# Row writes in place of adding writes, earlier first tokens, and hidden banks cleared by ScalarE

**Profiler page.** One profiled execution on the slowest core, in us unless ns is written; L12 is line 12 of the kernel. 1 busy time (PEld: TensorE's weight loads), 2 busy tenths in 40 slices (PEclk: granted clock), 3 DMA queues, 4 the chain that ended last, 5 costly groups with the idle time before them and its releaser, 6 DMA issues.

```text
span 216.4 us, 6826 instructions
## 1 busy us (share of the span) xinstructions
PE 187.9 (87%) x2558; PEld 148.2 (68%) x2558; DVE 108.0 (50%) x378; ACT 97.3 (45%) x394; POOL 82.0 (38%) x107
## 2 busy tenths in 40 slices
PE   7799699779989889889575996999999999999935
PEld 5699478356766766758554354888888788889734
DVE  5003545774336376665445860688776435252023
ACT  2004464497876575864213000555554455556300
POOL 8800300085665674966236310003223344324000
PEclk9799889999999999999955599999999999999985
DMA  6980003849999992100111199888988899921432
GB/s 169 387 199 20 0 0 89 157 131 193 200 191 158 400 429 113 39 1 21 37 34 55 41 325 328 275 247 267 280 254 244 263 236 278 260 28 21 82 120 84
DMA packets 20928, 36.01 MB, mean 166 GB/s; under 512 B 2070, under 2 KB 15768, under 8 KB 20384
## 3 DMA queue, kind: packets, MB, share of 16 engines
q1 hardware_dynamic: 18096, 33.17, 53.6%
q0 software_dynamic: 2192, 2.02, 5.7%
q10 hardware_dynamic: 608, 0.40, 0.6%
HBM read 27.43 MB, written 8.12 MB: 164 GB/s over the span
## 4 chain that ended last, share of the span: by engine, by line
PE 56%; issue 12%; DMA 10%; DVE 10%; ACT 6%; POOL 4%; ACTq 1%; another core or an unknown queue 1%; SPq 0%; POOLq 0%; DVEq 0%
PE ps L1403 10%; PE ps L1385 8%; PE ps L1392 5%; PE ps L1269 5%; ACT Eb L673 3%; DMA mid<-slots_in 3%; DMA fT<-in_places 3%; PE ps L1252 3%; PE ps L1204 3%; POOL Eb L562 2%; DMA mid<-sums 2%; PE ps L1361 2%; PE ps L1379 2%; DVE mx L852 2%; PE ps L1176 2%
## 5 line engine op out<-in xcount | busy, mean ns | idle before, releaser
L615 POOL DMA_INDIRECT sums<-mid,slot_row x11 | 18.2, 1655 | 55.1 <-DMA sums<-mid,slot_row 33.8
L772 ACT ACTIVATE mid<-ps,b1s 128x64 f32<-128x64 f32 x156 | 33.4, 356 | 2.0 <-PE ps L1392 2.0
L562 POOL TENSOR_TENSOR Eb<-Eb,rs 128x400 f32<-128x400 f32 (+2 forms) x23 | 20.2, 881 | 36.8 <-DVE rs L879 36.6
L1405 PE MATMUL ps<-vrep,mid 128*64 128x192 f32 x156 | 28.1, 330 | 0.0
L1403 PE MATMUL ps<-early,mid 128*64 x156 | 28.1, 330 | 0.0
L761 ACT ACTIVATE XT<-ps 128x256 f32<-128x256 f32 x13 | 5.0, 385 | 43.3 <-PE ps L1361 43.3
L1403 PEld LDWEIGHTS ps<-early,mid 128*64 128x64 f32 x156 | 20.3, 137 | 4.8 <-issue 2.3
L673 ACT ACTIVATE Eb<-ps,mx 128x100 f32<-128x100 f32 (+1 forms) x60 | 19.8, 346 | 5.9 <-DVE mx L852 3.0
L1385 PEld LDWEIGHTS ps<-XT,early 128*64 128x64 f32 x624 | 21.0, 138 | 1.5 <-issue 0.5
L1385 PE MATMUL ps<-XT,early 128*64 128x64 f32 x624 | 21.4, 222 | 0.3 <-issue 0.2
L852 DVE TENSOR_REDUCE mx<-ps 128x4 f32<-128x400 f32 (+2 forms) x23 | 13.4, 583 | 16.0 <-PE ps L1204 9.7
(11 more groups left out here) (203 smaller groups left out, 376.3 us busy)
## 6 DMA issues: line engine op xcount, KB each, us to landing
early<-in_w SPq DMA_DIRECT2D x26, 576.0 KB, 5.7
early<-in_w SPq DMA_DIRECT2D x4, 1152.0 KB, 14.5
slots_in<-zero SPq DMA_DIRECT2D x1, 3977.0 KB, 26.8
pT<-in_patches SPq DMA_DIRECT2D x6, 392.0 KB, 7.4
mid<-slots_in SPq DMA_DIRECT2D x22, 48.5 KB, 3.8
mid<-sums SPq DMA_DIRECT2D x2, 480.0 KB, 4.8
vrep<-values SPq DMA_DIRECT2D x2, 384.0 KB
wsb<-in_weights SPq DMA_DIRECT2D x1, 720.0 KB
```

The costliest lines, as they stand in the source:

```text
L562: pool.tensor_tensor(e, e, rs[0:m, i % NE_, 0:nh, None].broadcast_to([m, nh, w]), ALU.mult).then_inc(s_pr, 1)
L615: pool.indirect_dma_start(out=sums_of, out_offset=bass.IndirectOffsetOnAxis(ap=slot_row[:, b:b + 1], axis=0), in_=ysb[:, b % 3, :], in_off ...
L772: act.activation(hT[:, b % 2, f, HP * k:HP * k + HP], ps[:, 2 * (b % 2) + f // 3, c:c + HP], ACT.Gelu_apprx_tanh, bias=b1s[:, 2 * b + k, f ...
L1405: two = pe.matmul(ps[HP:P, 4 + b % 2, 0:D], hT[:, b % 2, f, HP:P], W2B[:, b % 2, f, :], start=(f == 0), stop=(f == FM - 1))
```

**Starting point.**

- median of 3 runs: 219.08 us (217.42 to 219.87)
- the profiled execution: 218.5 us, span 216.4 us
- granted TensorE clock, mean: 0.929
- PE busy: 187.9 us, 87% of the span
- ACT busy: 97.3 us, 45%
- DVE busy: 108.0 us, 50%
- POOL busy: 82.0 us, 38%
- share of the chain: PE 56%, issue 12%, DMA 10%, DVE 10%

**Computes.**

```python
h = concat([cls_tok, patches @ W + b + pos_emb])
h = h + attention(layernorm(h))            # own keys, and 100 memory keys, blended
x = layernorm(h)
probs = softmax(x @ gate_w + gate_b)
topv, topi = top_k(probs, 2); topv = topv / sum(topv)
comb = sum(topv[..., None] * one_hot(topi, 8), axis=2)
hid = gelu(einsum('bnd,edf->bnef', x, w1) + b1)      # 192 -> 768, per expert
y = einsum('bnef,efd->bned', hid, w2) + b2           # 768 -> 192
ffn = einsum('bne,bned->bnd', comb, y)
G = green_diag(-2 + clip(x @ v_w + v_b, -3, 3) - 1j)     # a scan over the 37 places
spec = clip(stack([G.real, G.imag], -1), -10, 10) @ out_w + out_b
out = h + ffn + bk_scale * spec
```

**Change tried.** The two tables now hold one choice each instead of one half each, so that every row is written once, by a plain indirect write, and both tables are zeroed beforehand; unused slots go to rows of their own. The writes no longer wait for one another. The residual is no longer written to the first table; VectorE adds `h` after the load. A table's rows are ordered so that one partition's five tokens lie side by side. ScalarE reads only two slot addresses before it issues the first tokens, and SyncE loads the weights of pair 1 once the tokens of pairs 0 and 1 have landed, not once the scatter is done. The warming products ahead of the stage are 7, not 11. From pair 2 on ScalarE clears the two hidden banks of a pair, two pairs ahead, behind its gelus, with one copy of constants at scale 0, and the first product into each bank region starts a new sum.

```diff
@@ -206,9 +207,9 @@
         xs_rows = xs_dram.rearrange("b p n -> (b p) n")
         xs_halves = xs_dram.rearrange("b (a p) n -> (b a) p n", a=2)
 
-        sums_of = nc.dram_tensor("sums", [2 * 6 * P, D], F32).ap()
-        sums = [sums_of[6 * P * k:6 * P * (k + 1), :] for k in range(2)]
-        assert 1 + N + P <= 6 * P
+        SECOND = 6 * P
+        sums = nc.dram_tensor("sums", [2 * SECOND + P * NB, D], F32).ap()
+        assert 1 + T * P <= SECOND
 
         FIN_BANK = (2, 3, 6, 7, 2 * ((NB - 1) % 2))
 
...
@@ -463,8 +464,7 @@
 
             sp.wait_ge(s_set, filled("zero"))
             sp.dma_start(xs_rows.rearrange("(p b) n -> p b n", p=P), zero[:, None, :].broadcast_to([P, T * E + 1, DS])).then_inc(s_zs, 16)
-            sp.dma_start(sums[0][1 + N:1 + N + P, :], zero[:, 0:D]).then_inc(s_dr, 16)
-            sp.dma_start(sums[1].rearrange("(p b) n -> p b n", p=P), zero[:, None, 0:D].broadcast_to([P, 6, D])).then_inc(s_dr, 16)
+            sp.dma_start(sums[0:2 * SECOND, :].rearrange("(p b) n -> p b n", p=P), zero[:, None, 0:D].broadcast_to([P, 2 * SECOND // P, D])).then_inc(s_dr, 16)
             sp.dma_start(b1T[:, :, :], b1).then_inc(s_b1, 16)
             for k in range(4):
                 e = slice(E // 4 * k, E // 4 * (k + 1))
...
@@ -473,11 +473,11 @@
             def load_w1(b):
 
                 w = b % NW
-                es = [nc.sync.value_load(ebi[0:1, 2 * b + k:2 * b + k + 1], min_val=0, max_val=E - 1) for k in range(2)]
                 if b >= NW:
                     sp.wait_ge(s_h1, 4 * (b - NW + 1))
                 for k in range(2):
-                    sp.dma_start(W1[:, w, k, :], w1[:, bass.DynSlice(es[k], 1), :].rearrange("p e f -> p (e f)")).then_inc(s_w1[w][k], 16)
+                    e = nc.sync.value_load(ebi[0:1, 2 * b + k:2 * b + k + 1], min_val=0, max_val=E - 1)
+                    sp.dma_start(W1[:, w, k, :], w1[:, bass.DynSlice(e, 1), :].rearrange("p e f -> p (e f)")).then_inc(s_w1[w][k], 16)
 
             def load_tokens(b):
 
...
@@ -487,21 +487,20 @@
                 for k in range(2):
                     sp.dma_start(xg[HP * k:HP * k + HP, b, :], xs_halves[bass.DynSlice(rows_[k], 1)].rearrange("b p n -> p (b n)")).then_inc(s_xg[b % 4], 16)
 
-            for t in range(T):
-                sp.wait_ge(s_dbr[dve_use["proj", t] % 3], read_count(dve_use["proj", t]))
-                sp.dma_start(sums[0][1 + P * t:1 + P * t + ROWS[t], :], h[0:ROWS[t], t, :]).then_inc(s_res, 16)
             sp.wait_ge(s_eb, 1)
             load_w1(0)
             sp.wait_ge(s_brow, 1)
-            sp.wait_ge(s_sct, 16 * 2 * T)
+            for b in range(2):
+                sp.wait_ge(s_xg[b], 32)
             load_w1(1)
             for b in range(2, NB):
                 load_tokens(b)
                 load_w1(b)
 
-            sp.wait_ge(s_add, 16 * LAST[0])
+            for b in range(LAST[0] - 3, LAST[0]):
+                sp.wait_ge(s_put[b % 3], 16 * (b // 3 + 1))
             for k, into in enumerate((acc, acc2)):
-                sp.dma_start(into[:, :, :], sums[k][1:1 + P * T, :].rearrange("(t p) n -> p t n", p=P)).then_inc(s_sld, 16)
+                sp.dma_start(into[:, :, :], sums[SECOND * k + 1:SECOND * k + 1 + P * T, :].rearrange("(p t) n -> p t n", p=P)).then_inc(s_sld, 16)
             rows = out.rearrange("b s d -> (b s) d")
             for t in range(0, T, 2):
                 sp.wait_ge(s_acc, t + 1)
...
@@ -552,7 +551,7 @@
 
             pool.wait_ge(s_cst, 16)
             pool.wait_ge(s_tok, T)
-            pool.tensor_copy(xk[:, :, :, ID], const("token")[:, None, :].broadcast_to([P, 2, T])).then_inc(s_id, 1)
+            pool.tensor_copy(xk[:, :, :, ID], const("token").rearrange("p (k t) -> p k t", k=2)).then_inc(s_id, 1)
 
             def divide(i):
 
...
@@ -605,28 +604,25 @@
             for r, v in enumerate((vrow, vrev)):
                 pool.dma_start(ar[B * r:B * r + B, :], v[:, :].rearrange("p (b s) -> p b s", b=B)).then_inc(s_ar, 16)
 
-            def add_blocks(b0, b1_):
+            def write_blocks(b0, b1_):
 
                 for b in range(b0, b1_):
-                    if b:
-                        pool.wait_ge(s_add, 16 * b)
                     pool.wait_ge(s_row, 2 * (b // 4 + 1))
                     pool.wait_ge(s_yc, b + 1)
-                    pool.indirect_dma_start(out=sums_of, out_offset=bass.IndirectOffsetOnAxis(ap=slot_row[:, b:b + 1], axis=0),
-                                            in_=ysb[:, b % 3, :], in_offset=None, compute_op=ALU.add).then_inc(s_add, 16)
-
-
-            pool.wait_ge(s_res, 16 * T)
-            pool.wait_ge(s_dr, 32)
-            add_blocks(0, 5)
+                    pool.indirect_dma_start(out=sums, out_offset=bass.IndirectOffsetOnAxis(ap=slot_row[:, b:b + 1], axis=0),
+                                            in_=ysb[:, b % 3, :], in_offset=None).then_inc(s_put[b % 3], 16)
+
+
+            pool.wait_ge(s_dr, 16)
+            write_blocks(0, 5)
             pool.wait_ge(s_sn, 1)
             pool.dma_start(bw[:, :, :], det[B:2 * B, 1:S + 1, 0:2]).then_inc(s_bwd, 16)
-            add_blocks(5, 7)
+            write_blocks(5, 7)
 
             pool.wait_ge(s_z, 1)
             for r in range(2):
                 pool.dma_start(feats[E + r:E + r + 1, :].rearrange("p (b s) -> p b s", b=B), ft[:, r, :]).then_inc(s_fe, 16)
-            add_blocks(7, LAST[0])
+            write_blocks(7, LAST[0])
 
         @block.scalar
         def _(act):
...
@@ -747,11 +743,12 @@
             act.activation(table[:, :], eps[0:1, 0:1], ACT.Gelu_apprx_tanh)
 
             act.wait_ge(s_brow, 1)
-            first = [nc.scalar.value_load(row_i[0:1, r:r + 1], min_val=0, max_val=2 * T * E) for r in range(4)]
-            act.wait_ge(s_sct, 16 * 2 * T)
-            for r in range(4):
-                b, k = divmod(r, 2)
-                act.dma_start(xg[HP * k:HP * k + HP, b, :], xs_halves[bass.DynSlice(first[r], 1)].rearrange("b p n -> p (b n)")).then_inc(s_xg[b], 16)
+            for b in range(2):
+                first = [nc.scalar.value_load(row_i[0:1, 2 * b + k:2 * b + k + 1], min_val=0, max_val=2 * T * E) for k in range(2)]
+                if b == 0:
+                    act.wait_ge(s_sct, 16 * 2 * T)
+                for k in range(2):
+                    act.dma_start(xg[HP * k:HP * k + HP, b, :], xs_halves[bass.DynSlice(first[k], 1)].rearrange("b p n -> p (b n)")).then_inc(s_xg[b], 16)
 
             def copy_rows(b):
 
...
@@ -771,6 +768,9 @@
                         c = P * (f % 3) + HP * k
                         act.activation(hT[:, b % 2, f, HP * k:HP * k + HP], ps[:, 2 * (b % 2) + f // 3, c:c + HP], ACT.Gelu_apprx_tanh,
                                        bias=b1s[:, 2 * b + k, f:f + 1]).then_inc(s_ge, 1)
+                if b + 2 < NB:
+                    act.wait_ge(s_ge, 2 * FM * (b + 1))
+                    act.activation(ps[:, 2 * (b % 2):2 * (b % 2) + 2, 0:3 * P], cst[:, 0:3 * P][:, None, :].broadcast_to([P, 2, 3 * P]), ACT.Copy, scale=0.0).then_inc(s_nil, 1)
 
             copy_rows(0)
             act.wait_ge(s_b1s, 1)
...
@@ -1022,13 +1022,12 @@
                     n = slice(b, min(b + 4, NB))
                     for r in range(b, min(b + 4, NB)):
                         dve.wait_ge(s_xg[r % 4], 32 * (r // 4 + 1))
-                    dve.tensor_scalar(slot_dummy[:, n], xg[:, n, ID], 0.0, const("dummy"), ALU.is_equal, ALU.mult).then_inc(s_row, 1)
+                    dve.scalar_tensor_tensor(out=slot_dummy[:, n], in0=xg[:, n, ID], scalar=0.0, in1=const("dummy")[:, n], op0=ALU.is_equal, op1=ALU.mult).then_inc(s_row, 1)
                     dve.wait_ge(s_row, b // 2 + 1)
-                    dve.scalar_tensor_tensor(out=slot_row[:, n], in0=xg[:, n, ID], scalar=const("half_rows"), in1=slot_dummy[:, n],
-                                             op0=ALU.add, op1=ALU.add).then_inc(s_row, 1)
+                    dve.tensor_tensor(slot_row[:, n], xg[:, n, ID], slot_dummy[:, n], ALU.add).then_inc(s_row, 1)
                 dve.wait_ge(s_y, 2 * b + 2)
                 if b >= 3:
-                    dve.wait_ge(s_add, 16 * (b - 2))
+                    dve.wait_ge(s_put[b % 3], 16 * (b // 3))
                 dve.tensor_scalar(ysb[:, b % 3, :], ps[:, 4 + b % 2, 0:D], xg[:, b, SHARE:SHARE + 1], None, ALU.mult).then_inc(s_yc, 1)
 
             dve.wait_ge(s_ct, 1)
...
@@ -1091,18 +1090,24 @@
 
                     for r in LAST:
                         dve.wait_ge(s_xg[r % 4], 32 * (r // 4 + 1))
-                    dve.tensor_scalar(gone[:, :], xg[:, LAST[0]:, ID], -1.0, None, ALU.add).then_inc(s_pick, 1)
+                    dve.tensor_scalar(gone2[:, :], xg[:, LAST[0]:, ID], float(SECOND), float(SECOND), ALU.is_gt, ALU.mult).then_inc(s_pick, 1)
                     dve.wait_ge(s_pick, 1)
+                    dve.scalar_tensor_tensor(out=gone[:, :], in0=xg[:, LAST[0]:, ID], scalar=-1.0, in1=gone2[:, :], op0=ALU.add, op1=ALU.subtract).then_inc(s_pick, 1)
+                    dve.wait_ge(s_pick, 2)
```

(38 more changed lines are left out.)

**After the run.** The edit saved 3.4% of the run time.

The changed kernel takes 212.3 us (median of 10 executions, 208.31 to 220.22), the kernel before 219.17 us on the same chip (215.99 to 222.45). The ratio is 0.966, with a 95% interval of 0.957 to 0.975. The profiled execution took 211.49 us, with a span of 209.6 us against 216.4 us.

A forecast was written before the change was run, and what follows sets the result against it. TensorE was taken to set the pace, with a start and an end that wait for transfers. Savings of 3.3 (pairs) + 2.5 (start) + 2 - 0.3 (tail) = 7.5 us gave 211.6 us, range 208.5 to 215.5 us.

The forecast's parts named there:

- 3.3 us for the pairs: Pairs 2 to 11 on TensorE: removing four zeroing products saves 0.33 us a pair, 10 x 0.33 = 3.3 us.
- 2.5 us for the start: Start of the stage: with only pair 0's weights ahead and two address loads fewer, first tokens come about 2.5 us sooner.
- 1.7 us for the tail: After pair 10: plain write and longer table rows save about 2 us together, less 0.3 us for adding h late.
- a part may be given back: Start of the stage: some of the tokens' 2.5 us may be lost because pair 1's weights start later; no size given.
- The way to a slower kernel that the prediction named: First pairs: late pair 1 weights and less warming idle TensorE at half clock, ending at 221 us; slower by over 1%: 0.03.

**Why the prediction was right.**

The predicted time was 211.6 us and the measured one 212.3 us, but the terms of its sum were off and made up for one another: of the 3.3 us for the pairs, 2.5 us for the start and 1.7 us for the tail, the profiles show 2.45, 0.45 and 3.56 us. That the total came so close is in part luck.

**The main cause of the gain is that the row writes no longer add.** With the writes by choice alone (zeroing products and the old start put back) the kernel took 213.9 us, where the kernel before took 219.0 us: 5.1 us, where the whole change brought 6.9 us. With the change in place except that the writes added and waited for each other again, it took 218.6 us, against 217.4 us for the kernel before, and its fastest execution, 214.4 us, was no faster than the fastest of the kernel before, 214.1 us: no gain is left. With plain writes that also wait for each other it took 210.9 us against 219.0 us, as fast as the change itself. So the waiting alone costs nothing that shows, and the adding is what made the queue too slow; adding writes that do not wait were not tried. The other shares are not known to the microsecond: with the old start alone put back the kernel took 214.8 us against 217.4 us, a gain of 2.6 us, less than with the old start and the zeroing products both put back (5.1 us), so medians of four executions do not part the single shares.

**The step that failed for the tail: it priced the write by its landing in a quiet moment.** The prediction took about 2 us off for the last write and the load of the tables, and put 0.3 us on for adding `h` later. The last write landed only 0.19 us sooner (3.36 against 3.55 us) and the load was 0.82 us shorter. The tail from pair 10's result on was 3.56 us shorter all the same, because the last write was issued 1.26 us sooner, its predecessor no longer in the way, and because the last ten products, 1.86 us at full clock instead of 3.54 us at half clock after 3.38 us of idle time, now ran beside VectorE's addition. The sooner issue stands in every trace with plain writes. The rest goes with the clock: where it stayed at full in pair 11's outputs, 18.1 to 18.8 us passed from the 13th transpose to the end, where it fell 19.5 to 21.5 us, and before the change 22.4 us. While weights load, an adding write is far dearer than it looks at the end: in the stretch from 138 to 206 us adding writes took 14.1% of the DMA engines' time and plain ones 4.7%, for the same bytes, with each write waiting for the one before in both. The Trainium skill, "DMA: Bandwidth & Descriptors", Rules for kernel authors, says that an accumulating transfer reads its destination and writes it later. The packets, 1680 against 624 in that stretch, would fit that; the reads themselves do not show, since the queue counts 1.09 MB in both.

**The adding queue was a second pace, hidden behind TensorE.** Before, its adds came every 5.2 us (146.82 to 199.12 us for eleven) beside pairs of 5.4 us, so it just kept up, and its last write came 1.4 us later behind the 13th transpose than a plain one (5.16 against 3.79 us). In the run that kept the adds but had the faster pairs, the writes came every 6.0 us beside pairs of 5.35 us, and the last one was issued 13.4 us after the 13th transpose instead of 3.8 us. What the pairs gained was spent there. That trace is of the slowest of its four executions, 220.05 us, and how far the writes fell behind in the others is not known; but the fastest, 214.4 us, still took longer than the slowest with plain, waiting writes, 212.8 us.

**The pairs: mechanism right, size a little high.** The prediction took 10 x 0.33 = 3.3 us off for the zeroing products of ten pairs. An undisturbed pair did fall from 5.05 to 4.72 us, and ScalarE's clear, estimated at 0.7 us and measured at 0.815 us, was never waited for by TensorE. The ten pairs became 2.45 us shorter, since what they take beyond ten undisturbed ones grew from 3.67 to 4.52 us (54.17 - 10 x 5.05 and 51.72 - 10 x 4.72). The profile shows TensorE waiting for 1.0 us of the first and 2.0 us of the second, 0.3 us of it for weights and the rest on nothing that it can name. With TensorE zeroing again, the pairs were back at 5.05 us; the whole time of that run, 212.4 us with the kernel before at 217.4 us, did not differ from the change beyond the scatter of the runs. So the pair's price is shown, and its worth in the total is not: the ratio was 0.982 (0.968 to 0.995), with the change whole 0.966 (0.957 to 0.975).

**The start: the tokens came as forecast, and most of the gain was not kept.** The prediction took 2.5 us off, because only pair 0's weights would be loading ahead of the first tokens and two address loads fewer would stand before their issue, and said that "a part may be given back". The first transpose came 2.33 us sooner after the row numbers: 1.08 us because the tokens were issued sooner, 1.25 us because they took less time. Pairs 0 and 1 then took 9.30 us, not 7.42 us, so that 0.45 us were left. The way to a slower kernel that the prediction named, less warming and late weights, did take place in small: the seven warming products did not reach up to the tokens, TensorE idled 1.9 us and ran most of pair 0 at half clock, and pair 1 waited 0.31 us for its weights. But the number of warming products is not what decides it. With eleven and the old start TensorE idled 1.59 us and the clock fell in pair 0 too (5.02 us). With ten and the new start, where no idle time was left, pair 0 took 3.59 us but pair 1 waited 2.0 us for its weights; that kernel was slower, 215.0 us, mostly in the later pairs and for a cause that stays open. In six traces with 1.59 to 3.41 us of idle time pair 0 took 4.9 to 5.1 us; only the kernel before, also with 1.59 us, ran it in 3.59 us. How much the new start is worth in the total stays open: with the old start the third transpose came 17.0, 18.0 and 18.9 us after the row numbers in three executions, with the new one and seven warming products 16.4 to 16.6 us in four.

**What to carry to other kernels.**

Price a scattered write by what it holds of the DMA engines while other loads run, not by its landing at the quiet end; where each row can get a place of its own, write it plainly and add after one load. Before taking time off the engine that sets the pace, look for a serial queue that just keeps up with it, here the adds at 5.2 us beside pairs of 5.4 us. And look at an engine's idle time before a late burst: shortening a transfer in front of it may also give back its clock. That did not come with every execution here.

**What the runs showed of the hardware that was not expected.**

TensorE's clock fell after idle time of the same length in one execution and not in another: 1.59 us before the first tokens, pair 0 in 3.59 us in the kernel before and in 5.02 us with the changed kernel's old start. It also fell where TensorE had not waited for longer than 0.4 us in the 10 us before. In the run with plain, waiting writes these are the windows (columns as above):

```profile
192.00:194.00 2.00, 1.62 (x56) 1.36 (x51) 0.42 (x1) 0.14 (x1) 1.21 (x1) 1.00 0.12 43
194.00:196.00 2.00, 2.00 (x19) 1.68 (x19) 0.00 (x0) 2.00 (x11) 0.00 (x0) 1.00 0.05 15
196.00:198.00 2.00, 2.00 (x17) 1.26 (x12) 0.00 (x0) 0.42 (x3) 0.00 (x0) 0.56 0.82 238
```

TensorE is busy throughout from 194 us on, with the spectral products and pair 11's outputs, and the clock is at half from about 196 us. What sets it off is not settled here. Such falls may be a part of the scatter between executions of one kernel (208.3 to 220.2 us for the changed one); which share is theirs was not measured. The stage before is another: the row numbers were written between 118.4 and 122.8 us after the start in the eight traces, although the experiments leave all that comes before them as the changed kernel has it.

The second surprise is SyncE. In the changed kernel's chain it stands for 6% of the span, and in the kernel before for none. Its issues of a pair's tokens and weights follow one another every 4.8 us (starts at 145.47, 150.18, 155.10 and 159.90 us), close to the 4.72 us of an undisturbed pair, with hardly a wait. It began them late, since pair 1's weights now wait for the tokens: its first issue of pair 2's tokens came at 133.57 us, 11.0 us after the row numbers, before the change at 128.2 us, 5.4 us after them. It would be the next to look at.
